# Layer norm, selective scan and 32 experts: first front over more PSUM banks, two more states summed as rows, small work moved between engines

**Trace summary.** One profiled execution on the slowest core, in us unless ns is written; L12 is line 12 of the kernel. 1 busy time (PEld: TensorE's weight loads), 2 busy tenths in 40 slices (PEclk: granted clock), 3 DMA queues, 4 the chain that ended last, 5 costly groups with the idle time before them and its releaser, 6 DMA issues.

```text
span 1365.7 us, 26543 instructions
## 1 busy us (share of the span) xinstructions
PE 1312.0 (96%) x9314; PEld 1233.5 (90%) x9314; DVE 1242.2 (91%) x1644; ACT 1193.1 (87%) x1990; POOL 1243.7 (91%) x625
## 2 busy tenths in 40 slices
PE   2599999999999999999999999999999999999998
PEld 2589999999999999999999999999999999999987
DVE  4598989999899999999999899999989999998987
ACT  3889899889889988999899989989998999988984
POOL 2789999999989999999999999999999999999996
PEclk9899999999999999999999999999999999999999
DMA  6544344534434544444444434434443444434442
GB/s 167 153 133 122 118 130 126 129 115 128 128 113 127 140 121 122 127 119 122 124 125 129 123 114 123 144 115 129 121 124 115 130 131 127 121 119 118 124 133 70
DMA packets 184533, 170.76 MB, mean 125 GB/s; under 512 B 42672, under 2 KB 167632, under 8 KB 184400
## 3 DMA queue, kind: packets, MB, share of 16 engines
q1 hardware_dynamic: 150608, 121.86, 30.7%
q10 hardware_dynamic: 33792, 47.20, 12.1%
HBM read 163.72 MB, written 5.24 MB: 124 GB/s over the span
## 4 chain that ended last, share of the span: by engine, by line
PE 53%; DVE 16%; POOL 12%; ACT 9%; issue 9%; ACTq 1%; SPq 0%; DMA 0%; DVEq 0%; POOLq 0%
PE pair_ps L849 22%; PE out_ps L967 12%; PE front_ps L849 7%; POOL state L468 6%; DVE state L750 5%; PE turn_ps L929 5%; PE out_ps L977 3%; ACT decay L546 3%; DVE acc L757 3%; POOL state L477 3%; POOL moe L483 2%; DVE u L767 2%; ACT L546 2%; DVE dt L738 2%; DVE moe L774 1%
## 5 line engine op out<-in xcount | busy, mean ns | idle before, releaser
L750 DVE TENSOR_TENSOR_SCAN state<-decay,state 128x512 f32<-128x512 f32 x512 | 615.0, 1213 | 70.6 <-ACT decay L546 67.4
L468 POOL TENSOR_TENSOR state<-du,b_rep 128x1024 f32<-128x1024 f32 x256 | 639.2, 2505 | 29.0 <-DVE u L767 28.9
L546 ACT ACTIVATE decay<-dt,neg_a 128x255 f32<-128x255 f32 x1024 | 437.2, 467 | 39.6 <-DVE state L750 27.2
L967 PE MATMUL out_ps<-w_down,moe 128*128 128x256 f32 x1536 | 353.0, 379 | 0.1
L483 POOL TENSOR_TENSOR moe<-moe,rw_rep 128x512 f32<-128x512 f32 x192 | 285.9, 1492 | 45.8 <-DVE moe L774 36.5
L967 PEld LDWEIGHTS out_ps<-w_down,moe 128*128 128x128 f32 x1536 | 283.1, 190 | 34.6 <-issue 0.5
L849 PE MATMUL pair_ps<-xnT_hi,w_up_hi 128*128 128x256 f32 x768 | 228.7, 298 | 8.9 <-ACT moe L554 8.7
L477 POOL TENSOR_TENSOR state<-state,c_rep 128x1024 f32<-128x1024 f32 x96 | 228.6, 2382 | 2.7 <-DVE state L750 2.7
L546 ACT ACT_TABLE_LOAD x176 | 225.8, 1283 | 3.1
L849 PE MATMUL pair_ps<-xnT_hi,w_gate_hi 128*128 128x256 f32 x768 | 223.2, 291 | 0.6 <-DVE moe L774 0.5
L849 PE MATMUL pair_ps<-xnT_hi,w_up_lo 128*128 128x256 f32 x768 | 217.6, 283 | 0.0
(11 more groups left out here) (112 smaller groups left out, 2055.2 us busy)
## 6 DMA issues: line engine op xcount, KB each, us to landing
w_down<-in_L_ffn_w_down_dram SPq DMA_DIRECT2D x384, 128.0 KB, 2.6
b_rep<-b_dram ACTq DMA_DIRECT2D x128, 256.0 KB, 3.4
rw_rep<-rw_dram SPq DMA_DIRECT2D x256, 96.0 KB, 2.6
rw_rep<-rw_dram SPq DMA_DIRECT2D x256, 64.0 KB, 2.7
c_rep<-b_dram ACTq DMA_DIRECT2D x96, 128.0 KB, 3.1
rw_rep<-rw_dram SPq DMA_DIRECT2D x256, 32.0 KB, 2.5
x_in<-L_attn_input_states_dram SPq DMA_DIRECT2D x16, 256.0 KB, 3.5
res<-L_attn_input_states_dram SPq DMA_DIRECT2D x16, 256.0 KB, 4.1
```

The lines of the kernel that those rows point to most:

```text
L468: pool.tensor_tensor(state[:, n % STATES, :, :], du2[:, q, :, :], b_rep[:, n // BCH % 2, n % BCH, :][:, None, :].broadcast_to([P, ET, T]), ...
L546: last = act.activation(decay[:, h, j, 1:T], dt[:, q, e, 1:T], ACT.Exp, scale=neg_a[:, e, n:n + 1])
L750: dve.tensor_tensor_scan(x, decay[:, h, :, :].rearrange("p e t -> p (e t)"), x, 0.0, ALU.mult, ALU.add).then_inc(scanned, 1)
L967: last = pe.matmul(out_ps[:, c, :], moe[:, p % RING, j, c * P:(c + 1) * P], w_down[:, p % RING, j, :], start=(p == 0 and j == 0 and c == 0 ...
```

**Starting point.**

| what | value |
|---|---|
| measured time, median of 3 | 1366.85 us |
| profiled execution, its own time | 1367.53 us |
| its span in the profile | 1365.7 us |
| TensorE busy | 1312.0 us, 96% |
| VectorE busy | 1242.2 us, 91% |
| ScalarE busy | 1193.1 us, 87% |
| GpSimd busy | 1243.7 us, 91% |
| mean granted TensorE clock | 0.995 |

**Computes.**

```python
xn = _layernorm(x, axis=-1)                                  # x: 16 x 256 x 256
# Layer norm, selective scan and 32 experts: first front over more PSUM banks, two more states summed as rows, small work moved between engines
hidden, gate = jnp.split(einsum('blh,he->bel', xn, W_in), 2, axis=1)
hidden = silu(conv(hidden, conv_kernel)[..., :l] + conv_bias)
dt, Bm, Cm = jnp.split(hs_ble @ W_x, [TR, TR + N], axis=-1)   # hs_ble: hidden by token
dts = softplus(dt @ W_dt + b_dt)
dA  = exp(dts * A);  dBu = dts * Bm * hs_ble
state = dA * state + dBu;  y = sum over n of state_n * Cm_n   # along the 256 tokens
y = (scan_out + hidden * D) * silu(gate);  out1 = y @ W_out
# Layer norm, selective scan and 32 experts: first front over more PSUM banks, two more states summed as rows, small work moved between engines
probs = softmax(xn @ router_w.T);  rw, sel = top_k(probs, 8);  rw = rw / sum(rw)
out2 = sum over e of w_e * ((silu(xn @ wg_e) * (xn @ wu_e)) @ wd_e)
x = x + out1 + out2
```

**Patch.** The first block's front is spread over more PSUM banks, with the router in banks of its own, and the input weights are split by halves of the channels, the gate's half nearly last. The first and the last block get slot lists of their own. ScalarE takes the normalisation and the scaling of the router's weights from VectorE; GpSimd takes the shift of the norm and the selection of the router. States 5 and 9 are no longer transposed: VectorE scans them into the decays' PSUM banks, multiplies them there by C and adds them to the sum, half by half, and ScalarE clears one column of the bank before it writes the next decays. Longer lists of slots and waits are cut here.

```diff
-    BY_ROW = [n for n in range(NS) if n in ((2, 4, 6, 8, 10, 12))]
+    BY_ROW = [n for n in range(NS) if n in ((2, 4, 5, 6, 8, 9, 10, 12))]
     BY_TURN = [n for n in range(NS) if n not in BY_ROW]
     NR, NT = len(BY_ROW), len(BY_TURN)
     assert BY_TURN[0] == 0
 
 
-    FRONT = ["xnT", "hid0", "hid1", "logits", "weightsT", "low", "lowT", "dt0", "dt1"]
-    BY_SCALAR = [name for name in FRONT if name not in ("xnT", "logits")]
+    FRONT = ["xnT", "hid0", "hid1", "low", "lowT", "dt0", "dt1"]
+    ROUTER = ["logits", "weightsT"]
+    BY_SCALAR = FRONT[1:]
...
-    UNIT_AT = [0, 1, 5, 19, 21, 24, 37, 39, 45, 53, 55, 57, 59, 65, 65, 83, 83, 84, 106, 109, 109, 115, 122, 122]
+    def stage(i):
+
+        return 0 if i == 0 else 2 if i == BLOCKS - 1 else 1
+    UNIT_AT = [[-48, -22, -8, 3, 22, 27, 27, 36, 37, 47, 51, 63, 63, 66, 72, 81, 81, 87, 96, 102, 108, 113, 113, 115],
+               [-3, -2, 4, 23, 26, 30, 30, 35, 36, 42, 45, 49, 49, 52, 55, 81, 85, 95, 101, 104, 108, 108, 114, 115],
+               [-7, 0, 14, 37, 38, 46, 51, 57, 65, 65, 66, 69, 71, 71, 77, 89, 105, 110, 134, 139, 139, 165, 185, 186]]
...
-    TURN_AT = [[12, 12], [17, 17], [28, 29], [49, 52], [67, 70], [79, 82], [107, 108], [116, 117], [120, 122], [127, 128]]
+    TURN_AT = [[[1, 8], [23, 27], [28, 31], [68, 68], [95, 104], [105, 111], [114, 114], [117, 119]],
+               [[6, 6], [17, 19], [34, 34], [60, 69], [93, 94], [107, 108], [109, 109], [116, 116]],
+               [[9, 12], [13, 31], [35, 43], [79, 80], [119, 119], [151, 151], [166, 184], [200, 210]]]
+    TURN_Y_AT, PROJECT_AT = [[128, 131], [130, 132], [227, 242]], [156, 153, 255]
...
+    ROWS_BY_VECTOR = [n for n in BY_ROW if n in ((5, 9))]
+    ROW_SUMS = sorted(BY_ROW, key=lambda n: n if n in ROWS_BY_VECTOR else n + ROW_LAG)
...
+        splits = [(w_in[0][:, :, 0:E], w_in[1][:, :, 0:E], w_in_rows[:, :, 0:E])]
...
+        GATE_SPLIT = 1 + (WGROUPS - 1) * 2 * HT
+        splits.insert(GATE_SPLIT, (w_in[0][:, :, E:2 * E], w_in[1][:, :, E:2 * E], w_in_rows[:, :, E:2 * E]))
...
+        def front_bank(i, name):
+
+            if i == 0 and name in ("hid1", "lowT", "dt1"):
+                return turn_ps[:, 0, :].rearrange("p (j t) -> p j t", j=2)
+            if i == 0 and name in ROUTER:
+                return turn_ps[:, 1, :].rearrange("p (j t) -> p j t", j=2)
+            return front_ps
...
+                pool.tensor_tensor(minus_mean[:, :], moments[:, :, 0], minus_one[:, :], ALU.mult).then_inc(mean_ready, 1)
                 pool.wait_ge(var_ready, i + 1)
                 pool.tensor_tensor(rstd[:, :], var_eps[:, :], minus_half[:, :], ALU.pow).then_inc(rstd_ready, 1)
+                pool.wait_ge(mean_ready, i + 1)
+                pool.wait_ge(rstd_ready, i + 1)
+                pool.tensor_tensor(shift[:, :], minus_mean[:, :], rstd[:, :], ALU.mult).then_inc(shift_ready, 1)
+
+            def select(i):
+                pool.wait_ge(rw_step, 2 * i + 1)
+                pool.tensor_tensor(rest[:, :, :], expl[:, :, :], rest[:, :, :], ALU.subtract).then_inc(selected, 1)
...
-                    if before in BY_ROW:
+                    if before in ROWS_BY_VECTOR:
+                        pool.wait_ge(scanned, half_at(at, before, 1))
+                    elif before in BY_ROW:
...
                 if n == 0 and h == 0:
                     act.wait_ge(dt_ready, i + 1)
-                if not (isinstance(i, int) and i == 0 and n == 0):
-                    act.wait_ge(scanned, half_at(i, n - 1, h))
+                before, of = (n - 1) % NS, i if n > 0 else i - 1
+                if before in ROWS_BY_VECTOR and of >= 0:
+                    act.wait_ge(row_summed, row_half(of, before, h))
+                    act.activation(decay[:, h, 1, 0:1], dt[:, q, 2 * h, 0:1], ACT.Copy, scale=0.0)
+                elif of >= 0:
+                    act.wait_ge(scanned, half_at(of, before, h))
...
+            def share(i):
+
+                act.wait_ge(rw_step, 2 * i + 2)
+                act.wait_ge(selected, i + 1)
+                if i > 0:
+                    act.wait_ge(weights_filled, i)
+                for c in range(TT):
+                    last = act.activation(rw[:, c, :], rest[:, c, :], ACT.Copy, scale=inv[:, c:c + 1])
+                last.then_inc(rw_ready, 1)
+
+            def normed(i):
+                act.wait_ge(shift_ready, i + 1)
+                for c in range(TT):
+                    last = act.activation(x_in[:, c, :], x_in[:, c, :], ACT.Identity, bias=shift[:, c:c + 1], scale=rstd[:, c:c + 1])
+                last.then_inc(xn_ready, 1)
...
-            def normed(i):
-                dve.wait_ge(rstd_ready, i + 1)
-                for c in range(TT):
-                    last = dve.tensor_scalar(x_in[:, c, :], x_in[:, c, :], moments[:, c, 0:1], rstd[:, c:c + 1],
-                                             ALU.subtract, ALU.mult)
-                last.then_inc(xn_ready, 1)
...
-                    dve.match_replace(rest[:, c, :], top[:, c, :], expl[:, c, :], -1.0)
+                    dve.match_replace(rest[:, c, :], top[:, c, :], expl[:, c, :], 0.0)
                 dve.tensor_reduce(topsum[:, :], top[:, :, :], AX_X, ALU.add).then_inc(rw_step, 1)
-                dve.wait_ge(rw_step, 3 * i + 1)
+                dve.wait_ge(rw_step, 2 * i + 1)
                 dve.reciprocal(inv[:, :], topsum[:, :]).then_inc(rw_step, 1)
-                dve.scalar_tensor_tensor(out=rest[:, :, :], in0=rest[:, :, :], scalar=0.0, in1=expl[:, :, :],
-                                         op0=ALU.is_lt, op1=ALU.mult).then_inc(rw_step, 1)
-                dve.wait_ge(rw_step, 3 * i + 3)
-                if not (isinstance(i, int) and i == 0):
-                    dve.wait_ge(front_filled, filled(i - 1, "weightsT"))
-                dve.scalar_tensor_tensor(out=rw[:, :, :], in0=rest[:, :, :], scalar=1.0,
-                                         in1=inv[:, :, None].broadcast_to([P, TT, X]), op0=ALU.mult, op1=ALU.mult).then_inc(rw_ready, 1)
...
-                dve.tensor_tensor_scan(x, decay[:, h, :, :].rearrange("p e t -> p (e t)"), x, 0.0,
-                                       ALU.mult, ALU.add).then_inc(scanned, 1)
+                a = decay[:, h, :, :].rearrange("p e t -> p (e t)")
+                dve.tensor_tensor_scan(a if n in ROWS_BY_VECTOR else x, a, x, 0.0, ALU.mult, ALU.add).then_inc(scanned, 1)
...
+            def row_product(i, n, h):
+
+                r = i * NR + BY_ROW.index(n)
+                dve.wait_ge(scanned, half_at(i, n, h))
+                dve.wait_ge(c_loaded[r % ROWS], (r // ROWS + 1) * 16)
+                x = decay[:, h, :, :]
+                dve.tensor_tensor(x, x, c_rep[:, r % ROWS, :][:, None, :].broadcast_to([P, 2, T]), ALU.mult).then_inc(row_ready[1], 1)
+
+            def add_half(i, q, n, h):
+
+                wait_summed(dve, i, ROW_SUMS.index(n) - 1, h)
+                row_multiplied(dve, i, n, h)
+                x = u2[:, q, 2 * h:2 * h + 2, :]
+                dve.tensor_tensor(x, x, decay[:, h, :, :], ALU.add).then_inc(row_summed, 1)
...
                 elif name in ("hid0", "hid1"):
                     if name == "hid0":
                         pe.wait_ge(front_read_v, i + 1)
-                        if first_pair(i):
-                            wait_split(pe, HT)
-                    else:
+                        if i == 0:
+                            pe.wait_ge(split[0], 1)
+                    elif i > 0:
...
-                    pe.wait_ge(front_read_a, read_a(i, "weightsT"))
-                    if first_pair(i):
+                    if i > 0:
+                        pe.wait_ge(weights_read, i + 1)
...
-                    pe.wait_ge(front_read_a, read_a(i, "lowT" if name == "dt0" else "dt0"))
+                    pe.wait_ge(front_read_a, read_a(i, "dt0" if name == "dt1" and i > 0 else "lowT"))
...
+            def router_logits(i, q):
+
+                if i > 0:
+                    pe.wait_ge(taps_done, 2 * i + 2)
+                else:
+                    pe.wait_ge(front_read_v, 1)
...
```

More of the change, by code:

```diff
@@ L68, in build @@
     ROWS = 2
+    ROW_LAG = 2.5
     BANKS = 2
@@ L79, in build @@
[L79 to L89, removed]
@@ new lines, in build @@
+    C_LOAD_AT = [[-11, 7, 26, 43, 44, 62, 69, 86], [-10, -10, 26, 40, 41, 61, 70, 80], [-22, -22, 31, 43, 57, 63, 82, 92]]
+    ROWS_BY_VECTOR = [n for n in BY_ROW if n in ((5, 9))]
+    ROW_SUMS = sorted(BY_ROW, key=lambda n: n if n in ROWS_BY_VECTOR else n + ROW_LAG)
+    PAIRS_BY_VECTOR = [p for p in range(PAIRS) if p in (())]
+    SPLIT_VECTOR_AT = [-108, -44, -32, -24, -14, -10, 4, 6, 17]
+    SPLIT_SCALAR_AT = [-115, -104, -102, -86, -73, -68, -51, -44, -41, -30, -28, -13, -7, -3, 0, 0, 10, 18]
@@ L263, in wait_alone @@
             eng.wait_ge(signal, value)
-        splits = [(w_in[0][:, k, :], w_in[1][:, k, :], w_in_d[k * P:(k + 1) * P, :]) for k in range(HT)]
+        w_in_rows = w_in_d.rearrange("(k p) e -> p k e", p=P)
```

(56 more changed lines are left out.)

256 lines of the change are left out of this document (169 added, 87 removed).

**Estimate beforehand.** The prediction took TensorE to bound the body and one chain through a single PSUM bank pair the start. It summed 1367 - 28 (transposes) - 9 (front) - 2 (last block) = 1328 us, range 1311 to 1347 us.

**Outcome.** The edit saved 1.2% of the run time.

The kernel after takes 1350.91 us (median of 4 runs, 1350.68 to 1351.04), against 1367.36 us before in the same comparison: a ratio of 0.9883, 95% interval 0.9871 to 0.9895. It is 16.5 us faster, where 39 us were forecast; the time lies above the forecast range of 1311 to 1347 us.

The account below looks back on a forecast made before the run.

Parts of the forecast that it names:

- first two terms of its sum: Body: 28 us from transposes of states 5 and 9 leaving TensorE; first block's front: 9 us.
- 28 us for the transposes: Body: states 5 and 9 leave TensorE, about 80% of their 35 us of TensorE time counted as saved.
- 9 us for the first block's front: Front: second input product (2.91 us) stops waiting for a convolution, router steps leave the chain; 9 us, bounded by weight transfers.
- 2 us for the last block: Last block: its own lists give about 2 us.
- 80% of those 35 us: Body: VectorE has little slack and next decays wait for product and sum, so 28 us of the 35 us counted.
- 6% to spare: Body, 495 us from 165 us on: VectorE and GpSimd each have some 6% to spare; TensorE busy 492.67 us.
- The one bank pair: First 40 us: the front is one chain through a single PSUM bank pair; TensorE works only about 15 us.
- 672 ns: VectorE: each of 64 products and 64 sums of the rows costs about 672 ns, 86 us together.
- near 1235 us: VectorE's total: loses about 46 us of additions and 28.7 us of normalisation, gains 86 us, ending at about 1235 us.
- the rival: Scans become the bound: 64 halves cost 86 us, slack takes about half, 1371 us; slower by over 0.2% given 0.04.
- two small steps: VectorE also gives away two small router steps, unpriced, beside the normalisation's 28.7 us.

**Why the prediction was right in direction and too large.**

The main cause of the 16.5 us is what was forecast: TensorE set the pace of the body, and 16 transposes fewer in each block shorten it. With everything else of the change in place and those transposes issued again (two other states transposed twice) the kernel took 1365.88 us (1365.1 to 1367.8 us in its six runs at the granted clock of the changed kernel's), and a block 81.51 us as before the change (81.49), against 80.51 us with the change. So the direction and its reason held. This needed VectorE's relief from the small work as well. The time itself, 1328 us forecast with a range of 1311 to 1347 us against 1350.91 us measured, missed by the first two terms of its sum: 28 us for the transposes gave 14.5 us, 9 us for the first block's front gave nothing by the start of the second block, and 2 us for the last block gave 2.1 us.

**The transposes' size.** The forecast took 35 us for 256 of 1280 transposes, from their group's busy time of 175.4 us, 137 ns each. A group's busy time is the union of pipelined instructions, each 277 ns long, and counts at the edges of the group what overlaps with its neighbours. Taken as the step from one matmul's end to the next, an undisturbed transpose costs 109 ns in the trace of before: 16 in a block are 1.75 us, 28 us in the kernel. A stretch of 96 such transposes back to back, put in ahead of the first scan in one run, shows it in one row (start us, us):

```profile
37.05 10.64 PE L1092 MATMUL out_ps<-ident 128*128 128x128 f32 x96
```

**How much of it comes through.** 80% of those 35 us was forecast; of the 1.75 us a block that the transposes cost, 0.98 us came, 56%, and 14.5 us between the second block's start and the last one's. With 2.7 us less GpSimd work in each block the period fell from 80.51 to 80.08 us. Runs with an unchanged body had 80.41 to 80.48 us, so GpSimd, which the forecast had counted as having 6% to spare, keeps back 0.3 to 0.4 of the missing 0.77 us; the rest wasn't traced to one engine. One ScalarE wait less left the block at 80.43 us. Less VectorE work (two sums cut to 128 of 512 channels) left it at 80.46 us, but VectorE's busy time fell by only 0.9 us a block there, a third of the cut on GpSimd, so VectorE isn't cleared. The busy shares misled: an engine that is busy for 94% of the time and waits for the others in between can still hold up the block.

**The front.** 9 us were forecast for the front over more banks. The first scan does start 6.7 us earlier (48.0 instead of 54.7 us), and the second block starts at the same 137 us as before: the first block's stretch grew from 82.2 to 89.0 us. The step that failed is that an earlier first scan was counted as time off the whole kernel. The one bank pair was also only part of what held the start: with three of the products put back in one bank the first scan came 2.5 us later, of the 6.7 us.

What makes the first block longer stays open in part; two things in it changed. The first is GpSimd's work: the same change puts more of the splitting of the weights into their hi and lo halves behind the first scan. GpSimd is busy there for 82.55 instead of 76.37 us, and idle for about the same time as before (6.4 and 5.8 us); four splits instead of two are 4.9 us of that. Windows before and after, from the first scan to the second block's (us, busy us of TensorE, its weight loads, VectorE, ScalarE and GpSimd with their instructions, granted clock, DMA share, GB/s):

```profile
54.70:136.90 82.20, 75.00 (x517) 70.27 (x518) 75.36 (x98) 74.45 (x126) 76.37 (x38) 0.94 0.41 117
```

```profile
48.00:137.00 89.00, 76.17 (x495) 70.61 (x496) 78.05 (x100) 72.73 (x130) 82.55 (x43) 0.90 0.45 129
```

But with three of these splits moved from GpSimd to VectorE the stretch was no shorter (90.1 us).

The second is the clock: the mean granted clock of the stretch is 0.90 instead of 0.94, and TensorE is busy at half clock for 14.7 instead of 8.0 us of it. At half clock a 256-column matmul came every 213 instead of 118 ns, so 6.7 us more of it cost TensorE about 3 us (an estimate from these numbers). In the trace of the kernel with less GpSimd work the clock was full from 54.0 us on, TensorE was busy at half clock for 3.2 us, and the stretch took 84.3 us. Three other executions of that same kernel, at a mean clock of 0.989 and 0.990 instead of 0.995, took 4.9 to 8.5 us more, so most of the 4.7 us between 89.0 and 84.3 seem to go with the clock and not with the work taken from GpSimd. Filler that kept the clock up ahead of the first scan only (89.1 us) left TensorE 13.3 us at half clock further on. Between 83 and 90 us the loss can be seen: in the changed kernel TensorE is busy for all of these 7 us at half clock and gets through 27 matmuls, in that other trace at full clock through 50. The fall follows 2.7 us in which TensorE waited for VectorE's convolution. What made that wait, the splits or the new lists beside them, wasn't separated.

**What held.** The last block's lists gave the 2 us that were forecast (88.9 to 86.8 us). The products and sums of the rows cost 692 and 678 ns, where 672 ns were taken. That VectorE would end near 1235 us was right too (1238.3 us), and the rival, in which the scans stall by a product and a sum at each half and the kernel ends at 1371 us, did not happen. But it is close by: with the rows alone put into the old slot lists the kernel took 1535.66 us, as ScalarE waited in its fixed order until each row was added (up to 4.2 us at a time) and TensorE waited for ScalarE behind it.

**What the forecast undervalued.** The move of normalisation and router steps off VectorE was entered as 28.7 us and "two small steps", there only to balance the rows' cost. Taken back it costs 68 us: 1418.73 instead of 1350.91 us. Beside a GpSimd instruction under way the router's scaling of 64 elements took 2192 ns instead of 225.

**What to carry to other kernels.**

Price pipelined work by the step from one instruction's end to the next, not by a group's busy time over its count; and before counting on a saving from the busiest engine, expect engines with 6% idle to be the next limit. To find which, take work from each in turn and read the period of a block: the share of the chain that ended last went from 16% to 34% on TensorE between two kernels whose periods were 80.51 and 80.46 us. Before an effect is put down to an edit, compare the granted clock of the two traces in the stretch in question. When a start-up is shortened, compare the start of the second round, not of the first: here the first scan came 6.7 us earlier and the second block at the same time. A new tie between engines whose queues have a fixed order needs a new order along with it.

**What the runs showed of the hardware.**

With the router's selection and scaling on VectorE, these two small instructions with two SBUF inputs ended within 0.1 us of the GpSimd instruction beside them in 15 of 16 blocks: the scaling of 64 elements took 2.3 us there, and 0.22 us in the first block, where GpSimd had nothing under way. It goes the other way too: GpSimd's product of u and dt took 2364 ns on the mean before and 3284 ns after, where in 15 of 16 blocks it starts under VectorE's sum of a row, which ends 1.1 us later. The Trainium skill, GPSIMD Engine Reference, section "Key points", says that GpSimd shares its SBUF interfaces with VectorE and contends with VectorE instructions that have two SBUF inputs; the traces agree, and show that the whole remainder of the other's instruction can be waited out.

In the changed kernel TensorE had nothing to do from 38.8 us until it transposed the first state at 51.3 us. Its granted clock fell to half (1.2 of 2.4 GHz) at 42.2 us and rose at 55.9 us, and matmuls of 256 columns behind the gap came at steps of 213 instead of 118 ns. With 96 transposes from 37.1 to 47.7 us it stayed at full until 54.8 us. The Trainium skill, TensorE: Matmul & The Clock Gate, section "Part 4: PE-mode transpose", says that the full clock doesn't engage for the transpose mode, which it says doesn't count as busy in the same way; in this run the fp32 transposes of the identity did keep it up.

The same kernel can take one course of the clock or the other, and the time goes with it: in six variants of the changed kernel the executions at a mean granted clock of 0.994 to 0.997 were on the median 5 to 8 us shorter than those at 0.985 to 0.992. In the kernel before, runs between 0.988 and 0.996 took the same time within their spread.
